# Four message-passing layers on one core: relation masks and shares of the last pass made for 14 groups at once

## The chip, the cores and the metric

The kernel runs on one core of a Trainium2 chip. The metric is the device time of one execution in microseconds (us); lower is better. One launch computes all four layers.

## The reference, cut to what matters

A graph of 12,500 nodes and 200,000 edges (sorted by `dst`) goes through four layers, each followed by a residual and a layer norm over 64 features:

```python
edge_index = jnp.stack([src, dst])
x = _layernorm(x + _L0_gnn_ref(x, edge_index, edge_weight, ...))   # weighted mean of the neighbours, two matrices, unit rows
x = _layernorm(x + _L1_gnn_ref(x, edge_index, edge_attr_64, ...))  # sum of relu(x[src] + edge_attr), two dense layers
x = _layernorm(x + _L2_gnn_ref(x, edge_index, ...))                # sum of [x_i, x_j - x_i] @ W.T, batch norm, leaky relu
x = _layernorm(x + _L3_gnn_ref(x, edge_index, edge_type_8, ...))   # attention, one softmax for each of 8 relations
```

The last layer is the one that the change is about. For each relation r it takes h = x @ W[r], a score for every edge of that relation and for a self loop at every node, a softmax over the edges that enter a node, and adds alpha * h[src] to the node:

```python
e = jax.nn.leaky_relu(s[src] + d[dst], negative_slope=0.2)
e = jnp.where(mask, e, -jnp.inf)
m = jax.ops.segment_max(e, dst, num_segments=N)
w = jnp.where(mask, jnp.exp(e - m[dst]), 0.0)
alpha = w / jax.ops.segment_sum(w, dst, num_segments=N)[dst]
out = out + jax.ops.segment_sum(alpha[:, None] * h[src], dst, num_segments=N) + br
```

## The kernel before, in words

**Groups.** The edges are cut into G = 196 groups of 1024 (128 partitions, S = 8 edges on each). A pass goes over all groups, and in each group GpSimd (POOL) issues eight indirect DMAs (L640, `gather_pass`), one for each of the eight edges of a partition; each fetches 128 rows of a table by the indices in `idx`. There are Q = 4 buffers of `gat` and of `idx`. Passes 0 to 2 (layers 0 to 2) gather 64 values a row from `x`, `x1_d` and `x2_d`; the last pass gathers 72 values from `rel_d`, which holds h and the source scores of every node and relation.

**Sums over the edges of a node.** VectorE (DVE) makes one-hot matrices `oh` (L1370) from each edge's destination, relative to the first node of the group, and TensorE multiplies them with the messages: a product of 128 nodes' sums for a group in PSUM. DVE adds that to `sum_t` at the group's place (`add_up`, and `add_sums` in the last pass, L1704). The place of a group is read from the table `win` by `group_windows`: a load into a register (L294), some arithmetic on registers, and a bound.

**Passes 0 to 2** run in `behind_the_pass`: a device loop of 28 groups a turn, on every engine its own list in program order. `pass0`, `pass1`, `pass2` also do the dense work of a block of 896 nodes behind the gathers, once every 14 groups: `block_of` gives its step j (0 to 13), and each engine has some of its pieces at some j. `s_block` tells that the block's sums are complete, `s_stage` that its operands are laid out, `s_mm` that its products are done, `s_mid` that DVE has taken them.

**The last pass** runs in `behind_the_gather`, in steps t of one group each: steps 0 to 55 are written out, steps 56 to 167 are a device loop of 28 steps a turn, and steps 168 to 227 are written out again. A step t does two things at once, on every engine in this order:

- `look` of group t: DVE makes `toh` (L1669), the 8 relations' mask of its edges, then `oht` (L1677) from the destinations in `drow`; TensorE looks up the destination scores (L1127); DVE multiplies them with `toh` (L1681), reduces (L1685) and adds to `score` (L1687).
- the sums of group a = t - 32 (LAG = 32), whose softmax weights `edge_w` are known by then: SyncE loads its h rows back from `he_d` (`reload`, L512), ScalarE (ACT) multiplies them by the weights into `msg` (`weigh`, L830, eight instructions), DVE lays alpha into the relation's own column of `msg` (`shares`, L1692 and L1694), TensorE makes the sums (`aggregate`, L1135; it waits for `s_msg` and for `s_more`, which `shares` increments), and DVE adds them in the next step (`add_sums`, L1704).

On DVE a step (`look_share_and_scan`) is, in program order: `add_sums` of group a-1 with its load of the group's first node, `shares` of a, the load of the first node of a+1, `look` of t with its own load and, in its middle, the one-hots of a+1 (L1370), and then a piece of the softmax of a chunk of CH = 14 groups, one at each of the 14 steps j of a chunk: copies, compares, scans over 1152 columns (L1711 to L1774), and `weights` (L1779, L1781) at j = 2, which makes `edge_w` of 14 groups and increments `s_alpha`.

On TensorE a step is `look` of t, then `aggregate` of a, then sometimes a piece of the softmax. On ScalarE it is `weigh` of a, then `landed` (store of the gathered rows to `he_d`, L817, and a copy of the source scores, L819), then `free_slot` of t-1, which gives the buffer back. SyncE's queue (`feed`) goes in this order in each step: the reload of a+1 (waits until group a-1 is weighed), the destinations of t+2 (waits until DVE is through with `look` of t), the indices of t+4 (waits for the buffer that `free_slot` gives back). POOL waits for the indices.

**After the last gather** there are 32 more steps without `look`, and then the dense part of the last layer (`dense_io(5)`, `scale_self`, `finish5`).

Of the kernel before, what the change touches and what calls it, by code (L numbers as in the profile page):

```python
# [5 lines left out]
P, S = 128, 8  # L6
# [3 lines left out]
Q = 4  # L10
# [36 lines left out]
def program(nc, x, src_p, dst_p, type_p, weight_p, dst_f, type_f, dst_c, dst_w, type_w, edge_attr, weights, out):  # L47
# [10 lines left out]
    with ExitStack() as ctx:  # L58
# [24 lines left out]
        toh, sel, sel2 = sb("toh", [P, 2, S, R]), sb("sel", [P, S, 2, 3 * R]), sb("sel2", [P, S, 2])  # L83
# [11 lines left out]
        wcols, wrows, wones = sb("wcols", [SG, 6, 2]), sb("wrows", [1, 8, G]), sb("wones", [1, G])  # L95
        wint = sb("wint", [1, 3, G], i32)
# [4 lines left out]
        def part_of(buf, at, *shape):  # L101
            size = 1
            for n in shape:
# [4 lines left out]
        xd = part_of(work, 0, 2, BT, D + 1)  # L108
        ya, yb = part_of(work, 910, BT, D), part_of(work, 1358, BT, D)
# [46 lines left out]
        numbers = p_b[0:P, 1, 512 - W:512]  # L156

# [52 lines left out]
        s_more = sem("s_more")  # L210
# [5 lines left out]
                      s_near, s_scores, s_laid, s_evict, s_leaky, s_gap, s_exp, s_parts, s_back, s_alpha, s_more, s_zero,  # L216
# [457 lines left out]
        def _(act):  # L674
# [49 lines left out]
            def pass0(it, c):  # L724
# [3 lines left out]
                if j == 2:  # L728
                    stage0(it, u, b)
# [33 lines left out]
            def pass2(it, c):  # L763
                j, b, u = block_of(it, c)
                if j == 3:
                    turn2(u, b)
# [55 lines left out]
            def weigh(it, i, lo_a):  # L822
# [98 lines left out]
        def _(pe):  # L921
# [151 lines left out]
            def pass2(it, c):  # L1073
                j, b, u = block_of(it, c)
                if live(c):
                    add_up(2, it, c, D, lambda s: gat[:, c % Q, s, 0:D])
                if j == 2:
                    wait_for(pe, s_act[2], b + 1)
                    wait_for(pe, s_stage[2], b + 1)
                    transposes(2, D + 1, lambda t: xd[:, u, t, :])  # L1080
                if j == 4:
# [8 lines left out]
                    ins.then_inc(s_mm[2], 1)  # L1090

# [163 lines left out]
        def _(dve):  # L1255
# [220 lines left out]
            def pass0(it, c):  # L1476
                j, b, u = block_of(it, c)
                ch.start()
                if live(c):
# [8 lines left out]
                    dve.sem_inc(s_free[q], 1)  # L1488
                if 1 <= c <= 2 * BODY:
# [33 lines left out]
            def pass1(it, c):  # L1523
                j, b, u = block_of(it, c)
                ch.start()
                if live(c):
# [4 lines left out]
                    one_hots(1, it, c)  # L1531
                if 1 <= c <= 2 * BODY:
# [16 lines left out]
            def pass2(it, c):  # L1549
                j, b, u = block_of(it, c)  # L1550
                ch.start()
                if live(c):
                    one_hots(2, it, c)
                if 1 <= c <= 2 * BODY:
                    ins = add_up(2, it, c, D)
                    if j == 1:
# [5 lines left out]
                elif j == 1:  # L1562
                    vec.memset(r1[0:1, 0:1], 0.0).then_inc(s_block, 1)
                if j == 1:
# [6 lines left out]
                if j == 2:  # L1571
# [503 lines left out]
```

## Time and profile before

| | |
|---|---|
| median of 3 runs | 8746.85 us (8745.72 to 8749.44) |
| the profiled execution's own time | 8747.98 us |
| its span, first to last instruction | 8746.1 us |
| busy: POOL, TensorE, DVE, ScalarE | 6086.8, 3639.5, 3074.5, 751.7 us |
| gathers of pass 0, from first to last start | 12.1 to 1983.3 us |
| gathers of passes 1 and 2 | 2016.1 to 5960.8 us |
| gathers of the last pass | 6225.4 to 8313.8 us |
| last `add_sums` of the last pass | 8488.6 us |

The profile is one execution. The busy shares of the page are means over stages with different limits, so the stages are looked at one by one: the gathers' pace in each, then what ended the idle time of POOL, then one step of the last pass on each engine. In a row of the timeline the first number is the start, the second the duration, both in us; in brackets stands how long the engine sat idle before it and what ended that. "issue" is idle time that no wait explains: the engine's sequencer loads registers, computes addresses and branches. Times of the profiled execution are 1.9 us from its own 8747.98 us (what lies around the span).

### The profile page before, as it was taken

Reading aid. Unit: us, or ns where it says so; the run is one execution under the profiler, and the core shown is the slowest. Engines: PE = TensorE matmul, PEld = TensorE weight load, DVE = VectorE, ACT = ScalarE, POOL = GpSimd, SP = SyncE. Lnnn points to the kernel's source line nnn. Section 1 sums busy time; section 2 is a strip of 40 time slices with the busy share of each in tenths; the row PEclk is TensorE's granted clock in tenths of the full one; section 3 lists DMA queues with packets and bytes.
Section 4 is the critical chain, followed back from the end, with each engine's and each line's share of the span. In section 5 each row is a group of like instructions: output and inputs, shape, how many; then the busy total and the mean of one; then the engine's idle time right before and its main releaser. Section 6 shows DMA issues by size and latency. Waiting matters only on the chain.

```text
span 8746.1 us, 85342 instructions
## 1 busy us (share of the span) xinstructions
PE 3639.5 (42%) x17786; PEld 3206.7 (37%) x17787; DVE 3074.5 (35%) x5808; ACT 751.7 (9%) x2319; POOL 6086.8 (70%) x6325
## 2 busy tenths in 40 slices
PE   3333434343434444343333333333314544545466
PEld 2333333333333333333333333332214444444454
DVE  4323233332222222222111111114336555555665
ACT  0000000000000000000000000001102222212230
POOL 6777777776777777776777777772477777767704
PEclk7565565655555655655556565655655665666675
DMA  2111111112222222221111111112534444434421
GB/s 55 30 30 30 30 31 29 31 30 50 55 57 56 56 56 56 58 55 29 28 29 28 29 29 28 29 28 62 170 94 120 118 112 111 115 103 115 122 60 24
DMA packets 573732, 520.89 MB, mean 60 GB/s; under 512 B 355547, under 2 KB 355547, under 8 KB 573344
## 3 DMA queue, kind: packets, MB, share of 16 engines
q0 software_dynamic: 200704, 212.34, 13.2%
q1 hardware_dynamic: 344256, 245.95, 10.4%
q10 hardware_dynamic: 28384, 58.61, 1.8%
q14 instruction: 290, 2.38, 0.1%
q8 instruction: 98, 1.61, 0.1%
HBM read 414.85 MB, written 100.74 MB: 59 GB/s over the span
## 4 chain that ended last, share of the span: by engine, by line
POOL 55%; issue 24%; DVE 11%; DVEq 5%; DMA 2%; PE 2%; POOLq 1%; ACT 0%; SPq 0%; ACTq 0%
POOL gat L640 54%; DVEq L294 2%; DVE oh L1370 2%; DMA rel_d<-sum_t 1%; DVE sel L1681 1%; DVE sel L1685 1%; PE p_b L1135 1%; POOL trip_s L667 1%; POOL trip L667 1%; DVE sum_t L1704 1%; DVE toh L1692 0%; DVEq L1673 0%; DVEq L1677 0%; DVE toh L1669 0%; DVE dtab L1768 0%
## 5 line engine op out<-in xcount | busy, mean ns | idle before, releaser
L640 POOL DMA_INDIRECT gat<-x_d,idx x3136 | 2964.8, 945 | 1012.7 <-issue 1012.7
L1028 PE MATMUL p_all<-oh,msg 128*66 128x128 f32 (+1 forms) x6272 | 1406.2, 418 | 2359.6 <-DVE oh L1370 2359.6
L1028 PEld LDWEIGHTS p_all<-oh,msg 128*66 128x66 f32 (+1 forms) x6272 | 1273.7, 228 | 2495.4 <-issue 2131.0
L640 POOL DMA_INDIRECT gat<-rel_d,idx x1568 | 1534.3, 978 | 818.7 <-issue 738.6
L640 POOL DMA_INDIRECT gat<-in_x,idx x1568 | 1485.6, 947 | 496.1 <-issue 486.9
L1370 DVE SCALAR_TENSOR_TENSOR oh<-dstf,fine_col,p_b 128x512 f32<-128x512 f32 x1578 | 1108.1, 744 | 391.9 <-issue 362.8
L1028 PE MATMUL p_all<-oh,gat 128*64 128x128 f32 x3136 | 700.5, 416 | 1221.7 <-DMA gat<-x_d,idx 1200.4
L1028 PEld LDWEIGHTS p_all<-oh,gat 128*64 128x64 f32 x3136 | 633.5, 224 | 1293.6 <-issue 1094.5
L1135 PE MATMUL p_b<-oh,msg 128*72 128x128 f32 x3136 | 659.9, 398 | 75.5 <-DVE msg L1694 47.4
L1135 PEld LDWEIGHTS p_b<-oh,msg 128*72 128x72 f32 x3136 | 600.0, 225 | 92.8 <-issue 81.0
L1462 DVE TENSOR_TENSOR sum_t<-sum_t,p_all 64x128 f32 (+1 forms) x588 | 162.1, 276 | 1325.1 <-PE p_all L1028 1322.2
L1127 PE MATMUL p_all<-trip_s,oht 128*128 x1616 | 139.4, 237 | 1172.3 <-DVE oht L1677 1171.3
L1530 DVE TENSOR_TENSOR ea<-ea,gat 128x512 f32<-128x512 f32 x196 | 136.3, 696 | 1348.0 <-DMA gat<-x_d,idx 1348.0
L1127 PEld LDWEIGHTS p_all<-trip_s,oht 128*128 128x128 bf16 x1616 | 117.2, 165 | 1223.2 <-issue 1223.2
L830 ACT ACTIVATE msg<-ea,edge_w 128x64 f32<-128x64 f32 x1568 | 395.9, 334 | 1158.8 <-DMA ea<-he_d 1067.1
L1483 DVE COPY msg<-edge_w 128x8 f32 (+1 forms) x196 | 34.7, 177 | 1258.9 <-DMA gat<-in_x,idx 1258.5
L747 ACT ACTIVATE msg<-ea 128x512 f32<-128x512 f32 x196 | 123.3, 629 | 1819.2 <-DVE ea L1530 1819.2
L667 POOL TENSOR_TENSOR trip<-trip 128x1792 f32<-128x1792 f32 (+2 forms) x21 | 50.2, 2390 | 254.2 <-DVEq L1996 251.7
L1677 DVE TENSOR_SCALAR oht<-drow,half_col 128x1024 bf16<-128x1024 int16 x202 | 102.3, 506 | 262.9 <-DVE toh L1669 133.4
L760 ACT ACTIVATE work<-p_all 65x896 f32<-65x896 f32 x14 | 12.8, 913 | 1961.5 <-PE p_all L956 1961.5
L1681 DVE TENSOR_TENSOR sel<-p_all,toh 128x384 f32<-128x384 f32 x202 | 112.7, 558 | 66.8 <-PE p_all L1127 50.0
L1484 DVE TENSOR_TENSOR msg<-gat,edge_w 128x512 f32<-128x512 f32 x196 | 134.4, 686 | 0.0
(273 smaller groups left out, 3215.8 us busy)
## 6 DMA issues: line engine op xcount, KB each, us to landing
he_d<-gat ACTq DMA_DIRECT2D x196, 288.0 KB
ea<-he_d SPq DMA_DIRECT2D x196, 288.0 KB
ea<-in_edge_attr SPq DMA_DIRECT2D x196, 256.0 KB, 2.7
gat<-x_d,idx POOLq DMA_INDIRECT x3136
drow<-dst_d SPq DMA_DIRECT2D x196, 256.0 KB
rel_d<-sum_t SPq DMA_DIRECT2D x14, 2016.0 KB, 7.1
gat<-in_x,idx POOLq DMA_INDIRECT x1568
gat<-rel_d,idx POOLq DMA_INDIRECT x1568
```

The lines of the kernel that those rows point to most:

```text
L294: v = eng.value_load(win[0:1, table, bass.ds(g, 1)], min_val=0, max_val=(NW * G << 16) - 1)
L640: nc.gpsimd.indirect_dma_start(out=gat[:, q, s, 0:width], out_offset=None, in_=table, in_offset=bass.IndirectOffsetOnAxis(ap=idx[:, q, s:s ...
L667: nc.gpsimd.tensor_tensor(v[:, :, 0:width], v[:, :, 0:width], v[:, :, width:2 * width], ALU.add)\
L830: ins = nc.scalar.activation(msg[:, u, s, 0:D], hre[:, u, s, 0:D], ACT.Identity, scale=edge_w[:, bass.ds(a, 1), s])
L1028: ins = nc.tensor.matmul(p_sum[0:width, c % 2, 0:W], lhs(s), oh[:, c % 2, s, :], start=(s == 0), stop=(s == S - 1))
L1127: ins = nc.tensor.matmul(p_sum[:, 0, s * 6 * R:(s + 1) * 6 * R], oht_tile[:, :, s], table, start=True, stop=True)
L1135: ins = nc.tensor.matmul(p_b[0:HROW, 0, 0:W], msg[:, u, s, :], oh[:, u, s, :], start=(s == 0), stop=(s == S - 1))
L1370: return vec.scalar_tensor_tensor(out=oh[:, u, cut, :], in0=bc(dst.unsqueeze(2), P, S // 2, W), scalar=fine_col[0:P, bass.ds(at, 1)], in1= ...
L1462: return vec.tensor_tensor(part, part, p_sum[0:width, (c - 1) % 2, 0:W], ALU.add)
L1484: vec.tensor_tensor(msg[:, c % 2, :, 0:D], gat[:, q, :, 0:D], by_tile(w, D), ALU.mult)\
L1530: vec.tensor_tensor(ea[:, q, :, :], ea[:, q, :, :], gat[:, q, :, 0:D], ALU.add).then_inc(s_pre, 1)
L1681: ch2(vec.tensor_tensor(sel[:, :, :, :].rearrange("p s c (k r) -> p s (c k) r", k=3), p_sum[0:P, 0, 0:S * 6 * R].rearrange("p (s c r) -> p ...
```

## The change

In the last pass `toh` becomes a buffer for 14 groups, filled by one comparison (`own_relations`) at j = 0 of a chunk; the comparison reads the relation numbers from PSUM (`relations`, a part of `numbers`) in place of `rel_col` in SBUF. `shares` goes: `weights` (j = 2) now also makes the mask and the product with alpha for all 14 groups in a new buffer `share` (two sides), and ScalarE copies a group's 64 values from there into `msg` as a ninth instruction of `weigh`. `aggregate` waits for `s_placed` in place of `s_more`; DVE increments it right behind `add_sums`. The group's first node, loaded when its one-hots are made, is kept in a register and used again by `add_sums` two steps later; only the first two steps of a loop turn load it anew.

In passes 0 to 2 some dense pieces move to another step j, and DVE gets waits ahead of `add_up`: in pass 0 for `s_stage` at j = 2, in pass 1 for `s_stage` at j = 3, in pass 2 for `s_mm` at j = 3 and for `s_mid` at j = 5. In pass 2 TensorE's products go ahead of that step's `add_up`. Three small tables of the start (`wrows`, `wones`, `wint`) are laid into buffers that are free then.

```diff
-        toh, sel, sel2 = sb("toh", [P, 2, S, R]), sb("sel", [P, S, 2, 3 * R]), sb("sel2", [P, S, 2])
+        toh, share = sb("toh", [P, CH, S, R]), sb("share", [P, 2, CH, S, R])
+        sel, sel2 = sb("sel", [P, S, 2, 3 * R]), sb("sel2", [P, S, 2])
...
+        relations = p_b[0:P, 1, 512 - W:512 - W + R]
@@ scalar, pass0
-                if j == 2:
+                if j == 1:
                     stage0(it, u, b)
@@ scalar, pass2
-                if j == 3:
+                if j == 1:
                     turn2(u, b)
@@ scalar, weigh
                 for s in range(S):
-                    ins = nc.scalar.activation(msg[:, u, s, 0:D], hre[:, u, s, 0:D], ACT.Identity,
-                                               scale=edge_w[:, bass.ds(a, 1), s])
-                ins.then_inc(s_msg, 1)
+                    nc.scalar.activation(msg[:, u, s, 0:D], hre[:, u, s, 0:D], ACT.Identity,
+                                         scale=edge_w[:, bass.ds(a, 1), s])
+                nc.scalar.activation(msg[:, u, :, D:HROW], share[:, (i - LAG) // CH % 2, lo_a % CH, :, :], ACT.Copy)\
+                    .then_inc(s_msg, 1)
@@ tensor, pass2
-                if live(c):
-                    add_up(2, it, c, D, lambda s: gat[:, c % Q, s, 0:D])
-                if j == 2:
-                    wait_for(pe, s_act[2], b + 1)
-                    wait_for(pe, s_stage[2], b + 1)
-                    transposes(2, D + 1, lambda t: xd[:, u, t, :])
-                if j == 4:
+                if j == 3:
                     wait_for(pe, s_stage[2], b + 2)
                     wait_for(pe, s_mid[2], b + 2)
                     wait_for(pe, s_block, b + (1 + NB))
...
                     ins.then_inc(s_mm[2], 1)
+                if live(c):
+                    add_up(2, it, c, D, lambda s: gat[:, c % Q, s, 0:D])
+                if j == 1:
+                    wait_for(pe, s_act[2], b + 1)
+                    wait_for(pe, s_stage[2], b + 1)
+                    transposes(2, D + 1, lambda t: xd[:, u, t, :])
@@ tensor, aggregate
-                wait_for(pe, s_more, a + 1)
+                wait_for(pe, s_placed, a + 1)
@@ vector, pass0
+                if j == 2:
+                    wait_for(dve, s_stage[0], b + 2)
                 if 1 <= c <= 2 * BODY:
                     ins = add_up(0, it, c, D + 2)
@@ vector, pass1
+                if j == 3:
+                    wait_for(dve, s_stage[1], b + 2)
                 if 1 <= c <= 2 * BODY:
                     ch(add_up(1, it, c, D))
@@ vector, pass2 (s_block at j = 2 for 1, xd at j = 0 for 1, its release at 1 for 2, sum_t back at 4 for 5)
+                if j == 3:
+                    wait_for(dve, s_mm[2], b + 3)
+                if j == 5:
+                    wait_for(dve, s_mid[2], b + 3)
                 if 1 <= c <= 2 * BODY:
                     ins = add_up(2, it, c, D)
...
@@ vector, the last pass
+            def own_relations(to, groups, first):
+
+                kinds = typef[:, bass.ds(first, groups), :].rearrange("p g s -> p (g s)")
+                return vec.tensor_tensor(to.rearrange("p g s r -> p (g s) r"), bc(kinds.unsqueeze(2), P, groups * S, R),
+                                         bc(relations.unsqueeze(1), P, groups * S, R), ALU.is_equal)
+
-            def look(t, u, loaded, meanwhile):
+            def look(t, u, loaded, meanwhile, at_chunk):
 
                 first, cnt, cum = group_windows(dve, 2, t)
-                ch(vec.tensor_tensor(toh[:, 0, :, :], by_tile(of_group(typef, t), R),
-                                     bc(rel_col[0:P, :].unsqueeze(1), P, S, R), ALU.is_equal))
...
-                        bc(toh[:, 0, :, :].unsqueeze(2), P, S, 6, R), ALU.mult))
+                        bc(toh[:, at_chunk, :, :].unsqueeze(2), P, S, 6, R), ALU.mult))
...
-            def shares(a, u):
-                ch(vec.tensor_tensor(toh[:, 1, :, :], by_tile(of_group(typef, a), R),
-                                     bc(rel_col[0:P, :].unsqueeze(1), P, S, R), ALU.is_equal))
-                vec.tensor_tensor(msg[:, u, :, D:HROW], toh[:, 1, :, :], by_tile(of_group(edge_w, a), R), ALU.mult)\
-                    .then_inc(s_more, 1)
...
-            def weights(k):
+            def weights(k, side):
...
-                vec.tensor_tensor(edge_w[:, bass.ds(k * CH, CH), :], grouped(p_a[0:P, 1, 0:S * CH]), grouped(rec[:, :]),
-                                  ALU.mult).then_inc(s_alpha, 1)
+                ch(vec.tensor_tensor(edge_w[:, bass.ds(k * CH, CH), :], grouped(p_a[0:P, 1, 0:S * CH]), grouped(rec[:, :]),
+                                     ALU.mult))
+                each = lambda v: v.rearrange("p g s r -> p (g s) r")
+                alpha = edge_w[:, bass.ds(k * CH, CH), :].rearrange("p g s -> p (g s)")
+                ch(own_relations(share[:, side, :, :, :], CH, k * CH))
+                vec.tensor_tensor(each(share[:, side, :, :, :]), each(share[:, side, :, :, :]),
+                                  bc(alpha.unsqueeze(2), P, CH * S, R), ALU.mult).then_inc(s_alpha, 1)
                 wait_for(dve, s_alpha, k + 1)
@@ vector, look_share_and_scan
+                fresh = i < 2 and (not isinstance(it, int) or t >= G - BODY)
                 if lo_a >= 1:
-                    add_sums(a - 1, within(group_windows(dve, 0, a - 1)[0], (NP - 1) // FW))
-                if lo_a >= 0:
-                    shares(a, u)
+                    if fresh:
+                        at_group[(i - LAG - 1) % BODY] = within(group_windows(dve, 0, a - 1)[0], (NP - 1) // FW)
+                    add_sums(a - 1, at_group[(i - LAG - 1) % BODY])
+                if 0 <= lo_a < G:
+                    dve.sem_inc(s_placed, 1)
+                k, j = chunk_of(it, i)
+                if j == 0 and lo < G:
+                    ch(own_relations(toh, CH, t))
                 ahead = lambda: None
                 if 0 <= lo_a + 1 < G:
                     at = within(group_windows(dve, 0, a + 1)[0], (NP - 1) // FW)
+                    at_group[(i - LAG + 1) % BODY] = at
                     ahead = lambda: one_hot(a + 1, 1 - u, at)
```

## Rows read from the trace of the kernel before

**Rows 1.** The page's chain of work that ended last, by engine
```profile
POOL 55%; issue 24%; DVE 11%; DVEq 5%; DMA 2%; PE 2%; POOLq 1%; ACT 0%; SPq 0%; ACTq 0%
```

**Rows 2.** POOL's groups by line: busy us, mean ns | idle before, what ended it
```profile
L640 POOL DMA_INDIRECT gat<-x_d,idx x3136 | 2964.8, 945 | 1012.7 <-issue 1012.7
L640 POOL DMA_INDIRECT gat<-rel_d,idx x1568 | 1534.3, 978 | 818.7 <-issue 738.6 <-DMA idx<-key_d 80.1
```

**Rows 3.** L640 by stretch: window, us, POOL busy (instructions), PEclk, DMA share, GB/s
```profile
6250.00:6570.00 320.00, 242.28 (x256) 0.51 0.39 94
6600.00:6800.00 200.00, 152.45 (x157) 0.59 0.49 119
7200.00:7600.00 400.00, 285.38 (x292) 0.59 0.43 110
7600.00:7900.00 300.00, 205.29 (x209) 0.65 0.41 108
8110.00:8310.00 200.00, 152.52 (x156) 0.59 0.47 120
```

**Rows 4.** Passes 0, 2: PE, PEld, DVE, ACT, POOL busy (instructions), PEclk, DMA
```profile
400.00:600.00 200.00, 75.97 (x355) 69.64 (x355) 62.55 (x132) 2.67 (x5) 151.22 (x161) 0.57 0.16 31
...
4400.00:4600.00 200.00, 75.69 (x335) 66.76 (x335) 36.00 (x66) 0.91 (x1) 150.96 (x161) 0.58 0.16 29
```

**Rows 5.** Timeline of DVE, one step of the device loop
```profile
7281.43 0.28 DVE L1704 TENSOR_TENSOR sum_t<-sum_t,p_b 72x128 f32 x1
7281.85 0.23 DVE L1692 TENSOR_TENSOR toh<-typef,rel_col 128x64 f32<-128x64 f32 x1
7282.20 0.23 DVE L1694 TENSOR_TENSOR msg<-toh,edge_w 128x64 f32<-128x64 f32 x1
7283.77 0.23 DVE L1669 TENSOR_TENSOR toh<-typef,rel_col 128x64 f32<-128x64 f32 x1 [1.34 <-issue]
7284.94 0.49 DVE L1677 TENSOR_SCALAR oht<-drow,half_col 128x1024 bf16<-128x1024 int16 x1 [0.94 <-DVE toh L1669]
...
7288.26 0.19 DVE L1687 TENSOR_TENSOR trip<-trip,sel 128x16 f32 x1
...
7292.11 0.28 DVE L1704 TENSOR_TENSOR sum_t<-sum_t,p_b 72x128 f32 x1 [1.23 <-issue]
```

**Rows 6.** Timeline of ACT, then of PE, in the same step
```profile
7285.20 0.81 ACT L830 ACTIVATE msg<-ea,edge_w 128x64 f32<-128x64 f32 x3
7285.91 0.20 ACT L819 ACTIVATE trip<-gat 128x8 f32 x1
...
7286.92 3.33 PE L1135 MATMUL p_b<-oh,msg 128*72 128x128 f32 x16 [0.24 <-issue]
```

**Rows 7.** DVE's groups by shape, 6990 to 7600 us
```profile
L1745 DVE TENSOR_TENSOR work<-work 112x1024 f32<-112x1024 f32 x4 | 5.0, 1244 | 2.2 <-DVE trip L1687 2.2
...
L1711 DVE COPY xs<-trip 128x896 f32 x4 | 4.3, 1085 | 2.7 <-DVE trip L1687 2.7
```

**Rows 8.** Timeline of a gather beside a DVE operation on 1152 columns
```profile
6861.09 1.36 DVE L1734 TENSOR_TENSOR work<-work 112x1152 f32<-112x1152 f32 x1
6861.24 2.02 POOL L640 DMA_INDIRECT gat<-rel_d,idx  x1 [0.30 <-issue]
6863.57 0.94 POOL L640 DMA_INDIRECT gat<-rel_d,idx  x1 [0.30 <-issue]
```

**Rows 9.** Lines L640 and L1704 alone: counts, min/median/max ns, first and last start
```profile
L640 POOL DMA_INDIRECT gat<-rel_d,idx x1568: 938/944/2532, 6225.4 to 8313.8; - x196
...
L1704 DVE TENSOR_TENSOR sum_t<-sum_t,p_b x196: 274/282/285, 6574.3 to 8488.6; 72x128 f32 x196
```

**Rows 10.** Timeline of a late step without `look`
```profile
8450.26 0.28 DVE L1704 TENSOR_TENSOR sum_t<-sum_t,p_b 72x128 f32 x1 [0.33 <-PE p_b L1135]
8450.57 0.22 DVE L1692 TENSOR_TENSOR toh<-typef,rel_col 128x64 f32<-128x64 f32 x1
...
8451.20 1.94 PE L1135 MATMUL p_b<-oh,msg 128*72 128x128 f32 x16 [1.25 <-DVE msg L1694]
8451.71 1.41 DVE L1370 SCALAR_TENSOR_TENSOR oh<-dstf,fine_col,p_b 128x512 f32<-128x512 f32 x2 [0.65 <-issue]
...
8453.45 0.28 DVE L1704 TENSOR_TENSOR sum_t<-sum_t,p_b 72x128 f32 x1 [0.34 <-PE p_b L1135]
```

More of the change, by code:

```diff
@@ L94, in program @@
         ends_g, ends_i = sb("ends_g", [SG, 2, 2]), sb("ends_i", [SG, 4, 2], i32)
-        wcols, wrows, wones = sb("wcols", [SG, 6, 2]), sb("wrows", [1, 8, G]), sb("wones", [1, G])
-        wint = sb("wint", [1, 3, G], i32)
+        wcols = sb("wcols", [SG, 6, 2])
         xs, xt = sb("xs", [128, 2, BT, D]), sb("xt", [128, 2, BC])
@@ L108, in program @@
         xd = part_of(work, 0, 2, BT, D + 1)
+        once = ea[0:1, :, :, :].rearrange("p q s d -> p (q s d)")
+        wrows, wones = once[:, 0:8 * G].rearrange("p (c g) -> p c g", c=8), once[:, 8 * G:9 * G]
+        wint = drow[0:1, :, :].rearrange("p u e -> p (u e)").bitcast(i32)[:, 0:3 * G].rearrange("p (c g) -> p c g", c=3)
         ya, yb = part_of(work, 910, BT, D), part_of(work, 1358, BT, D)
@@ L209, in program @@
         s_sd, s_block, s_redo, s_go = sem("s_sd"), sem("s_block"), sem("s_redo"), sem("s_go")
-        s_more = sem("s_more")
+        s_placed = sem("s_placed")
         s_self = sem("s_self")
@@ L215, in program @@
                       *s_oh[3], *s_oh[5], *s_agg, *s_sum.values(), s_scan_copy, *s_drow, s_drused, s_shifted,
-                      s_near, s_scores, s_laid, s_evict, s_leaky, s_gap, s_exp, s_parts, s_back, s_alpha, s_more, s_zero,
+                      s_near, s_scores, s_laid, s_evict, s_leaky, s_gap, s_exp, s_parts, s_back, s_alpha, s_placed, s_zero,
                       *s_xs, *s_xfree, *s_tr.values(), *s_stage.values(), *s_mid.values(), *s_act.values(), *s_mm,
@@ L1561, in pass2 @@
                     dve.sem_inc(s_free[(c - 1) % Q], 1)
-                elif j == 1:
+                elif j == 2:
                     vec.memset(r1[0:1, 0:1], 0.0).then_inc(s_block, 1)
-                if j == 1:
+                if j == 0:
                     loaded(2, it, c, u)
@@ L1570, in pass2 @@
                         .then_inc(s_act[2], 1)
-                if j == 2:
+                if j == 1:
                     wait_for(dve, s_act[2], b + 1)
                     dve.sem_inc(s_xfree[2], 1)
-                if j == 5:
-                    wait_for(dve, s_mm[2], b + 3)
+                if j == 4:
                     vec.tensor_copy(sum_t[0:D, nodes(b, HB)], p_a[0:D, 0, 0:HB])
@@ L1795, in look_share_and_scan @@
                     at = within(group_windows(dve, 0, a + 1)[0], (NP - 1) // FW)
+                    at_group[(i - LAG + 1) % BODY] = at
                     ahead = lambda: one_hot(a + 1, 1 - u, at)
                 if lo < G:
-                    look(dve.snap(t) if not isinstance(it, int) else t, u, it * (8 * BODY) + 16 * (i // 2 + 1), ahead)
+                    look(dve.snap(t) if not isinstance(it, int) else t, u, it * (8 * BODY) + 16 * (i // 2 + 1), ahead, j)
                 else:
@@ L1802, in look_share_and_scan @@
                 if 2 * CH <= lo < G + 2 * CH:
-                    for at_step, piece in ((0, own_sums), (2, weights)):
-                        if j == at_step:
-                            piece(k - 1)
+                    if j == 0:
+                        own_sums(k - 1)
+                    if j == 2:
+                        weights(k - 1, (i // CH - 2) % 2)
                 if CH <= lo < G + CH:
@@ L1948, in _ @@
                 dve.wait_ge(s_table, 4)
+                ch.start()
+                ch(vec.tensor_copy(numbers, iota[0:P, :]))
                 with dve.Fori(0, G // 2) as it:
@@ L1951, in _ @@
                         ch.start()
-                        look(dve.snap(it * 2 + u), u, it * 16 + 16, lambda: None)
+                        t = dve.snap(it * 2 + u)
+                        ch(own_relations(toh[:, 0:1, :, :], 1, t))
+                        look(t, u, it * 16 + 16, lambda: None, 0)
                 vec.memset(r1[:, :], 0.0).then_inc(s_sum[4], 1)
```

2 lines of the change are left out of this document (1 added, 1 removed).

## The prediction

> **What bounds the kernel now.** I read the chain of waits first: POOL and "issue", which here is mostly POOL between two gathers, hold 79% of it [rows 1]. So the kernel lives from the pace of the gathers, and DVE, TensorE and ScalarE matter only where they break that pace or where no gather is left. Then I compared the gathers of the passes [rows 2]: in passes 1 and 2 one takes 945 ns and POOL waits for nothing but its own issue; in the last pass one takes 978 ns, and 80.1 us are waits for indices, "DMA idx<-key_d". Somebody gives the index buffers back too late there.
>
> Who, the windows tell [rows 3]. A window counts the gathers at both edges, so I take half a one off: eight gathers (a group) take 10.02 us at the start of the pass, 10.22 us at 6600 to 6800, 10.98 us at 7200 to 7600, 11.51 us at 7600 to 7900, and 10.29 us at the end. The first, second and last stretch are the steps that are written out; the slow ones are the device loop. The gathers are the same there, so the slow stretches follow DVE's step. The timeline shows why [rows 5]: from one `add_sums` to the next are 10.68 us (7281.43 to 7292.11), and DVE is hardly ever waiting for another engine; its gaps are "issue" (1.34 and 1.23 us, the loads of a group's first node) and its own last result. Other steps carry a scan or more and are longer. TensorE begins `aggregate` 5.5 us into the step and is through at 8.8 us; ScalarE has weighed the group 0.9 us before that begins [rows 5, 6].
>
> In passes 0 to 2 it is otherwise: 161 gathers in 200 us, 9.97 us a group, DVE busy for 63 and 36 of 200 us [rows 4]. There POOL alone sets the time.
>
> **What leaves DVE's step.** `shares`: L1692 starts 0.42 us after `add_sums`, L1694 0.35 us after L1692, and the two loads behind it cannot be issued before; without them they start 0.35 us earlier. The mask L1669: 0.23 us, and the operation behind it waits for its result, so 0.25 us. The load ahead of `add_sums`: the gap before L1669 holds two loads (1.34 us), the gap before L1370 in a late step one (0.65 us), so a load is 0.69 us. Together 1.29 us a step, 18.1 us in 14 steps [rows 5, 10].
>
> **What comes to DVE.** Three operations on 128x896 per 14 steps, one at j = 0 and two at j = 2. No row has this form; 128x896 copied takes 1085 ns, and 112x1024 of two operands 1244 ns, 1089 ns for 896 columns [rows 7]. I take 1.1 us plus 0.07 us for the wait on each result: 3.5 us per 14 steps. Upper end: twice that (a broadcast operand from PSUM might be slow), 7.0 us; lower end: the 1.1 us alone, as the columns have to be streamed.
>
> So DVE's mean step falls by (18.1 - 3.5) / 14 = 1.04 us (0.79 at the upper end): 10.98 to 9.94 us, and 11.51 to 10.47 us in the worst stretch. Without DVE in the way POOL needs 10.22 to 10.29 us, mean 10.26 us. DVE gets ahead, by 0.3 us a step, except in the worst stretch, which has some groups with a second `look` window; 26 groups there at 0.2 us are 5 us of waits that I leave in.
>
> **Gathers of the last pass.** 34 groups at 10.02 us and 162 at 10.26 us are 2003 us, the first slow gather adds 1.6 us [rows 9], the remaining waits 5 us. To this comes a collision [rows 8]: a gather that meets DVE's 1.36 us operation on two SBUF operands took 2.02 us for 0.94. The new product of mask and alpha is of that kind, with 1.1 us. Bounds: 0 if it never meets one, 1.1 us for each of 14. I take 0.5 us each, 7 us, since most such operations meet a gather at some point of its 1.25 us. Sum 2017 us, against 2089 us from first start to last end [rows 9]: 72 us less.
>
> Of the products' 7 us one rule says something else. The Trainium skill (SBUF — State Buffer, "Who interferes with whom") has a DVE instruction with two SBUF inputs hold the read port that it shares with GpSimd for the whole instruction, against a GpSimd instruction that reads SBUF, and infers that making descriptors for a DMA needs only the write side, so that a `tensor_tensor` does not stall it. By the inference the 7 us would be 0 and the time 8651 us; by the lock taken in full it would be 15 us, and 8666 us. The trace speaks for the lock: the gather ended 0.81 us after the DVE operation [rows 8].
>
> **The steps after the last gather** now take 174.8 us, 8313.8 to 8488.6 [rows 9]. The last fifteen are alike, 3.19 us each [rows 10]: `add_sums` frees the bank, L1692 and L1694 follow, and TensorE starts 0.94 us after `add_sums` on "DVE msg L1694". With `s_placed` right behind `add_sums` (0.31 us) it starts after about 0.45 us: 0.49 us less, 7 us in all. What is late next is ScalarE, whose weighing gets a ninth instruction. Its price: 0.20 us, the 128x8 copy, to 0.27 us, one of the three L830 that take 0.81 us [rows 6]; I take 0.25 us. A group is weighed two steps ahead, so it stays hidden while a step is over 2.5 us. The seventeen steps before that have softmax pieces; there the missing `shares` give 0.25 us each and the missing load 0.65 us in about half, 10 us, less 3 us for the two `weights` steps, partly under TensorE. DVE also enters this part 4 us less late. Together 18 us.
>
> **In the gather steps ScalarE's ninth instruction costs nothing:** it is covered by the 0.9 us between the end of weighing and `aggregate`; if that cover goes (`aggregate` moves 0.6 us earlier in the step), the loop still has the 0.3 us that are left. Behind it on ScalarE stand the store and `free_slot`; 0.25 us there is little against three buffers of 10 us.
>
> **Passes 0 to 2, priced at nothing.** In pass 0 DVE waits at j = 2 for ScalarE's two copies, which start at j = 1, a whole gather time (9.97 us) before; in pass 1 for an operation of its own from the step before; in pass 2 for two products that TensorE now does ahead of the sum, and for DVE's own copies. Behind DVE stand its `add_up` and, in pass 2, the return of a gather buffer, which POOL misses only after three more groups, 30 us. The cover is DVE's idle 70%; if it were gone, every wait would stand in the gathers. The moved pieces issue no DMA, and the queues of SyncE and POOL keep their order. The tables of the start are the same work at another place.
>
> **Sum.** 72 + 18 = 90 us off the profiled execution's own 8747.98 us gives 8658 us; that execution is 1.1 us above the median of the runs, 8746.85 us, which is nothing beside the rest. I predict **8658 us**.
>
> **Rivals.** *DVE stays the pace* (0.16): a part of the 1.04 us is not on the path, because TensorE's softmax pieces end the step or the loads hide behind a piece that nobody waits for. At 10.75 us a group in the 112 groups of the loop, now about 11.1, 39 us go there, and with the 18 us behind the gathers the time is 8691 us. For it: many gaps before L1704 end with a piece's last operation running on. Against it: the written-out steps reach 10.22 us with the same pieces.
>
> *The loop is held by another ring* (0.08): indices and reloads stand in one SyncE queue, each behind the wait for the other, so POOL's index waits stay though DVE is faster. Then only the 18 us are left: 8730 us. Against it: the written-out steps have the same queue and no such waits.
>
> *Slower, by the waits in passes 0 and 2* (0.06): the 28 waits ahead of `add_up`, with the buffer's return behind them in pass 2, stop the gathers. They must cost over 90 / 28 = 3.2 us each to bring the time above that of before; at 5 us each it is 8798 us. For it: these passes are 68% of the time, and any hold there counts in full. Against it: no gather of those passes is waiting [rows 4].
>
> *It doesn't do what it says* (0.05): ScalarE's ninth instruction holds `s_msg` back by as much as DVE gives, within 0.2% of 8747 us.
>
> **How the numbers follow.** Forecast 0.65. Its own bounds: products at 0 and no left-over waits, 8646 us; three operations at the upper end, products at 15 us, and TensorE's granted clock on its lower level in the late steps (3.33 us for 1.94 us [rows 6, 10], 1.4 us in 15 steps, 21 us), some 8700 us. With the first rival inside, 8635 to 8705 us leaves out 2 in 10. 0.2%, 17.5 us, is about what a measurement of this kernel can tell from no change. Faster by more 0.89 (forecast, the first rival and the second, whose 8730 is at the edge), within it 0.05, slower 0.06.
>
> **What would show it.** Right: index waits of the last pass from 80 us to under 30; 292 gathers at 7200 to 7600 become about 310; the last gather starts near 8242; no L1669, L1692 in the step; `add_sums` follow each other by 2.7 us at the end. Wrong: the last gathers of passes 0 and 2 start later than 1983.3 and 5960.8 us (the third rival); DVE still full in the loop (the first); index waits as before (the second); gathers beside the new product over 2 us (the port).

## The result and the profile after

The changed kernel takes **8640.68 us** (median of 6 runs, 8639.12 to 8644.29) against 8746.28 us for the kernel before in the same comparison (6 runs, 8739.5 to 8752.81): a ratio of 0.9879, 95% interval 0.9867 to 0.9892. The prediction was 8658 us, 8635 to 8705 us. The profiled run took 8643.3 us, its span is 8641.4 us.

The page's chain of work that ended last, by engine:

```profile
POOL 63%; issue 24%; DVE 6%; DMA 3%; DVEq 1%; PE 1%; POOLq 1%; ACT 0%; SPq 0%; ACTq 0%
```

POOL has gained eight points, and DVE and its queue have lost nine [rows 1]. POOL's groups by line (busy us, mean ns | idle before, what ended it):

```profile
L644 POOL DMA_INDIRECT gat<-x_d,idx x3136 | 2966.9, 946 | 1013.0 <-issue 1013.0
L644 POOL DMA_INDIRECT gat<-rel_d,idx x1568 | 1533.8, 978 | 741.8 <-issue 733.2 <-DMA idx<-key_d 8.5
```

The waits for indices in the last pass went from 80.1 to 8.5 us, and those 8.5 us are 28 ordinary pauses of 0.30 us; the gathers themselves are as long as before [rows 2]. The windows, line L644 by stretch (window, us, POOL busy (instructions), PEclk, DMA share, GB/s):

```profile
6250.00:6570.00 320.00, 242.42 (x255) 0.52 0.40 94
6600.00:6800.00 200.00, 152.16 (x158) 0.66 0.47 118
7200.00:7600.00 400.00, 305.53 (x311) 0.62 0.48 121
7600.00:7900.00 300.00, 228.68 (x235) 0.63 0.46 120
```

The device loop now holds 311 gathers where 292 stood, and 235 where 209 stood [rows 3]: eight gathers take 10.31 and 10.23 us there (half a gather off for the edges), the pace of the written-out steps. The lines of the gathers and of `add_sums` alone:

```profile
L644 POOL DMA_INDIRECT gat<-x_d,idx x3136: 940/944/1462, 2015.1 to 5962.2; - x196
L644 POOL DMA_INDIRECT gat<-in_x,idx x1568: 938/944/2282, 11.5 to 1982.3; - x196
L644 POOL DMA_INDIRECT gat<-rel_d,idx x1568: 940/944/2536, 6227.3 to 8237.7; - x196
...
L1714 DVE TENSOR_TENSOR sum_t<-sum_t,p_b x196: 274/283/284, 6575.0 to 8383.5; 72x128 f32 x196
```

Passes 0 to 2 end where they ended, within 1.4 us. The last gather starts 76.1 us earlier and the last `add_sums` 105.1 us earlier [rows 9]; behind that nothing changes (257.5 us to the end of the span before, 257.9 us now). So the gain stands in two places: among the gathers of the last pass, and in the steps behind the last of them. A DVE timeline of the device loop shows the first:

```profile
7271.16 1.09 DVE L1681 TENSOR_TENSOR share<-typef,p_b 128x896 f32<-128x896 f32 x1
7272.28 1.09 DVE L1796 TENSOR_TENSOR share<-share,edge_w 128x896 f32<-128x896 f32 x1
7273.96 0.28 DVE L1714 TENSOR_TENSOR sum_t<-sum_t,p_b 72x128 f32 x1 [0.59 <-DVE share L1796]
7276.98 0.49 DVE L1693 TENSOR_SCALAR oht<-drow,half_col 128x1024 bf16<-128x1024 int16 x1 [2.74 <-remote]
...
7284.89 0.28 DVE L1714 TENSOR_TENSOR sum_t<-sum_t,p_b 72x128 f32 x1 [0.50 <-DVE work L1734]
```

No 128x64 mask stands between `add_sums` and `oht`, and the gap ahead of `add_sums` is 0.50 to 0.59 us where it was 1.23 us [rows 5]. The 2.74 us ahead of `oht` hold the two loads of the step (1.34 us in the kernel before [rows 5]). "remote" is a releaser that the profile doesn't name, and it isn't the gathered rows: ScalarE's copy of their source scores, for which `look` waits, was through at 7274.90 us. How near DVE is to the gathers shows in the time from that copy to `oht`. Its median over steps 84 to 111 is 10.27 us in the kernel before and 1.15 us in the changed one; 0.72 us is the least there, as `oht` then starts as soon as the scores are in. In steps 140 to 167, the last turn of the loop, the median is still 7.89 us (10.79 us before), but POOL no longer waits.

Why DVE's lateness reached POOL shows in SyncE's queue, which loads a step's destinations and behind them the indices. Its waits from 7200 to 7600 us (us in total, times, longest), in the kernel before and then in the changed one:

```profile
SPq L246 <- DVEq L1688: 328.4, 37, 10.8
...
SPq L250 <- DVEq L1704: 165.9, 38, 8.1
SPq L250 <- ACTq L816: 155.6, 38, 6.1
```

L1688 and L1704 are the point behind `look` where DVE gives the destinations' buffer back, L816 is `free_slot` on ScalarE. Before, the queue stood behind DVE for 328.4 of 400 us, and the index loads stood there with it; now it waits about as long for the gathers' buffers.

The prices of the new operations, DVE's groups by shape from 6990 to 7600 us:

```profile
L1796 DVE TENSOR_TENSOR share<-share,edge_w 128x896 f32<-128x896 f32 x4 | 4.4, 1093 | 0.1
L1681 DVE TENSOR_TENSOR toh<-typef,p_b 128x896 f32<-128x896 f32 x4 | 4.4, 1088 | 1.0 <-DVE sum_t L1714 1.0
```

They were taken at 1.1 us, and the comparison with its broadcast operand in PSUM is no slower than the product on two SBUF operands. ScalarE's ninth instruction, by line and shape, is 240 ns where 0.25 us was taken, and nothing waits ahead of it:

```profile
L836 ACT ACTIVATE msg<-share 128x64 f32<-128x64 f32 x196 | 47.0, 240 | 0.0
```

The second place, a timeline of a late step without `look`:

```profile
8351.69 0.28 DVE L1714 TENSOR_TENSOR sum_t<-sum_t,p_b 72x128 f32 x1
8352.17 1.94 PE L1140 MATMUL p_b<-oh,msg 128*72 128x128 f32 x16 [0.67 <-DVEq L1810]
8352.97 1.40 DVE L1375 SCALAR_TENSOR_TENSOR oh<-dstf,fine_col,p_b 128x512 f32<-128x512 f32 x2 [1.00 <-DVE sum_t L1714]
...
8354.29 0.28 DVE L1714 TENSOR_TENSOR sum_t<-sum_t,p_b 72x128 f32 x1
```

TensorE starts 0.48 us after `add_sums`, released by DVE's queue (L1810, `s_placed`), where it took 0.94 us; `add_sums` follows 2.12 us after that start, where it took 2.25 us. Together 2.60 us a step for 3.19 us [rows 10]. TensorE's clock is not the reason: the sixteen products take 1.94 us in both kernels.

### The profile page after: what moved, and what is told of

Same layout as the page of the kernel before. It is cut to its first block, busy times and chain, and to the rows that moved or that the text cites. A ratio compares the mean times of both kernels' runs of the same rounds, so it can differ in the third digit from the quotient of the medians.

```text
span 8641.4 us, 84308 instructions
## 1 busy us (share of the span) xinstructions
PE 3621.8 (42%) x17786; PEld 3191.5 (37%) x17787; DVE 2986.4 (35%) x5262; ACT 789.9 (9%) x2515; POOL 6088.2 (70%) x6325
## 3 DMA queue, kind: packets, MB, share of 16 engines
q1 hardware_dynamic: 344256, 245.95, 10.4%
## 4 chain that ended last, share of the span: by engine, by line
POOL 63%; issue 24%; DVE 6%; DMA 3%; DVEq 1%; PE 1%; POOLq 1%; ACT 0%; SPq 0%; ACTq 0%
POOL gat L644 62%; DMA rel_d<-sum_t 1%; DVE oh L1375 1%; DVEq L298 1%; DMA idx<-key_d 1%; DMA gat<-rel_d,idx 1%; POOL trip_s L671 1%; POOL trip L671 1%; PE p_b L1140 0%; DVE trip_s L2017 0%; POOLq L250 0%; DVE trip L2017 0%; DVE sel L1697 0%; DVE sel L1701 0%; DVE sum_t L1714 0%
## 5 line engine op out<-in xcount | busy, mean ns | idle before, releaser
L644 POOL DMA_INDIRECT gat<-x_d,idx x3136 | 2966.9, 946 | 1013.0 <-issue 1013.0
L644 POOL DMA_INDIRECT gat<-rel_d,idx x1568 | 1533.8, 978 | 741.8 <-issue 733.2
L644 POOL DMA_INDIRECT gat<-in_x,idx x1568 | 1485.3, 947 | 495.3 <-issue 486.2
L1488 DVE COPY msg<-edge_w 128x8 f32 (+1 forms) x196 | 34.7, 177 | 1258.7 <-DMA gat<-in_x,idx 1258.3
L1693 DVE TENSOR_SCALAR oht<-drow,half_col 128x1024 bf16<-128x1024 int16 x202 | 102.7, 509 | 610.1 <-remote 589.2
L1697 DVE TENSOR_TENSOR sel<-p_all,toh 128x384 f32<-128x384 f32 x202 | 112.6, 558 | 64.9 <-PE p_all L1132 47.9
```

What stands on the lines that cost most here:

```text
L644: nc.gpsimd.indirect_dma_start(out=gat[:, q, s, 0:width], out_offset=None, in_=table, in_offset=bass.IndirectOffsetOnAxis(ap=idx[:, q, s:s ...
L1697: ch2(vec.tensor_tensor(sel[:, :, :, :].rearrange("p s c (k r) -> p s (c k) r", k=3), p_sum[0:P, 0, 0:S * 6 * R].rearrange("p (s c r) -> p ...
```

## The experiments

All ratios are against the kernel before on the same chip. It took 8753.69 us beside the first four kernels and 8757.45 us beside the last four, so their microseconds don't compare with 8640.68 us, but their ratios do. The table is worked out from the starts and ends of each profiled execution. "Gathers" is the first start to the last end of the last pass; "waits" is what the pauses between them have beyond the ordinary 0.30 us; then the time from the last gather's start to the 164th `add_sums`, over the next seventeen, and over the last fifteen.

| kernel | ratio [95%] | gathers | waits | to the 164th | seventeen | fifteen |
|---|---|---|---|---|---|---|
| before | 1 | 2089.4 | 77.6 | 26.3 | 100.6 | 47.9 |
| after | 0.9879 [0.9867, 0.9892] | 2011.3 | 0.2 | 15.9 | 90.3 | 39.6 |
| moves_only | 0.9993 [0.9984, 1.0002] | 2082.7 | 75.4 | 26.0 | 102.1 | 47.9 |
| load_once_only | 0.9916 [0.9902, 0.9929] | 2035.8 | 24.2 | 16.3 | 92.2 | 47.8 |
| mask_only | 0.9961 [0.9947, 0.9975] | 2054.5 | 55.9 | 24.5 | 102.7 | 47.9 |
| share_only | 0.9953 [0.9940, 0.9967] | 2060.3 | 48.5 | 21.7 | 101.8 | 43.4 |
| after_load_twice | 0.9925 [0.9911, 0.9938] | 2036.5 | 20.9 | 17.2 | 100.4 | 44.1 |
| after_sbuf_numbers | 0.9889 [0.9874, 0.9904] | 2023.1 | 0.3 | 15.9 | 92.3 | 39.6 |
| after_tenth | 0.9881 [0.9866, 0.9896] | 2011.3 | 0.1 | 15.9 | 91.7 | 39.6 |
| after_no_moves | 0.9883 [0.9868, 0.9898] | 2015.1 | 0.3 | 15.9 | 89.5 | 40.1 |

**moves_only: the kernel before with the pieces of passes 0 and 2 moved and the waits ahead of `add_up`.**

```diff
-                if j == 2:
+                if j == 1:
                     stage0(it, u, b)
...
+                if j == 3:
+                    wait_for(dve, s_mm[2], b + 3)
+                if j == 5:
+                    wait_for(dve, s_mid[2], b + 3)
                 if 1 <= c <= 2 * BODY:
                     ins = add_up(2, it, c, D)
```

> The kernel before with nothing but the moved pieces and the new waits of passes 0 to 2. Theory (they stand under gathers that never wait): 8746 us, within 5 us of before; last gathers of passes 0 and 2 start at 1983 and 5961 us as before. Rival (the waits hold the gathers): 28 waits at 3 to 5 us, 8830 to 8890 us. Second rival (these moves bring a part of the measured 106 us): 8720 us or less.

Measured 8748.0 us (8741.84 to 8753.09), no difference from no change. The last gathers of passes 0 and 2 start at 1985.4 and 5968.1 us, 2 and 7 us later than expected; but kernels that leave these passes alone (load_once_only, mask_only, share_only) have them at 1984.7 to 1986.1 and 5965.4 to 5966.0 us. That is the third rival's own kernel. It has 56 waits, 14 each in passes 0 and 1 and 28 in pass 2, and not the 28 that the rival counted; they cost nothing that can be told from the difference between runs.

**load_once_only: the kernel before, and the first node kept in a register.**

```diff
+                fresh = i < 2 and (not isinstance(it, int) or t >= G - BODY)
                 if lo_a >= 1:
-                    add_sums(a - 1, within(group_windows(dve, 0, a - 1)[0], (NP - 1) // FW))
+                    if fresh:
+                        at_group[(i - LAG - 1) % BODY] = within(group_windows(dve, 0, a - 1)[0], (NP - 1) // FW)
+                    add_sums(a - 1, at_group[(i - LAG - 1) % BODY])
```

> The kernel before with the group's first node kept in a register for add_sums, nothing else. Theory (DVE's step paces the device loop, a load is 0.69 us of it, and the loop was 0.69 us a step behind the gathers): index waits of the last pass from 80 to under 30 us, 65 us less in the gathers, 16 us less behind them, 8665 us. Rival (indices and reloads in SyncE's queue hold the loop): index waits stay at 70 to 80 us, 8735 us.

Measured 8679.37 us (8675.26 to 8683.53). DVE's timeline in the loop:

```profile
7274.58 0.28 DVE L1704 TENSOR_TENSOR sum_t<-sum_t,p_b 72x128 f32 x1 [0.59 <-DVE ea L1713]
...
7276.95 0.23 DVE L1669 TENSOR_TENSOR toh<-typef,rel_col 128x64 f32<-128x64 f32 x1 [1.37 <-issue]
```

POOL's group of the last pass, by line, in the same kernel:

```profile
L640 POOL DMA_INDIRECT gat<-rel_d,idx x1568 | 1534.1, 978 | 762.3 <-issue 727.6 <-DMA idx<-key_d 34.7
```

The gap ahead of `add_sums` falls to 0.59 us, by 0.64 us; the two loads ahead of L1669 stay (1.37 us). This load alone takes away more than half of the index waits, and 10.0 and 8.4 us behind the gathers: it is the largest of the three parts. The first rival, that it hides behind a piece that nobody waits for, falls, and so does the second, that the queue of indices and reloads holds the loop by itself. The theory expected more of it in the gathers, 65 us where 54 us came and index waits under 30 us where 34.7 us stayed, and a little less behind them, 16 us for 18 us.

**mask_only: the kernel before, and the mask of `look` made for 14 groups at j = 0.**

```diff
-                ch(vec.tensor_tensor(toh[:, 0, :, :], by_tile(of_group(typef, t), R),
-                                     bc(rel_col[0:P, :].unsqueeze(1), P, S, R), ALU.is_equal))
...
+                if j == 0 and lo < G:
+                    ch(own_relations(toh, CH, t))
```

> The kernel before with look's relation masks made for 14 groups at once, nothing else. Theory (0.25 us less a step, 1.17 us more per 14 steps, 0.17 us a step net): 19 us less in the gathers, 2 us behind them, 8725 us; index waits near 60 us. Rival (the mask ran under a wait for other engines): 8746 us.

Measured 8717.99 us (8715.19 to 8726.46). DVE's timeline in the loop:

```profile
7276.32 0.23 DVE L1702 TENSOR_TENSOR msg<-toh,edge_w 128x64 f32<-128x64 f32 x1
7278.68 0.48 DVE L1685 TENSOR_SCALAR oht<-drow,half_col 128x1024 bf16<-128x1024 int16 x1 [2.12 <-issue]
```

POOL's group of the last pass:

```profile
L644 POOL DMA_INDIRECT gat<-rel_d,idx x1568 | 1521.1, 970 | 796.5 <-issue 740.3 <-DMA idx<-key_d 56.3
```

From the product of `shares` to `oht` are 2.36 us, where 2.74 us stood [rows 5]: the mask is worth 0.38 us a step, not 0.25 us. 22 us of the gain are waits, near the 19 us expected; another 13 us are gathers that collided less (970 ns mean for 978), which nobody forecast. 123 gathers took over 0.98 us there where 141 did before. The shifted phase that the last section shows can do that; that it did is not shown, and it may not come again.

**share_only: the kernel before, and `shares` replaced by `weights` and ScalarE's copy.**

```diff
+                nc.scalar.activation(msg[:, u, :, D:HROW], share[:, (i - LAG) // CH % 2, lo_a % CH, :, :], ACT.Copy)\
+                    .then_inc(s_msg, 1)
...
-                if lo_a >= 0:
-                    shares(a, u)
+                if 0 <= lo_a < G:
+                    dve.sem_inc(s_placed, 1)
```

> The kernel before with the shares made for 14 groups in weights and laid into the messages by ScalarE, nothing else. Theory (0.35 us less a step, 2.34 us more per 14 steps, 0.18 us net): 20 us less in the gathers; behind them TensorE starts 0.45 us after add_sums for 0.94, 11 us less: 8715 us. Rival (ScalarE's ninth instruction holds the messages back): 8740 us or more, and TensorE waits for ScalarE ahead of aggregate in most steps.

Measured 8713.39 us (8709.93 to 8716.34). The waits of TensorE from 6600 to 8200 us (us in total, times, longest):

```profile
PE p_all L1132 <- DVE oht L1688: 768.3, 154, 9.7
...
PE p_b L1140 <- ACT msg L836: 2.7, 11, 0.4
```

The timeline of a late step of the same kernel:

```profile
8447.14 0.28 DVE L1709 TENSOR_TENSOR sum_t<-sum_t,p_b 72x128 f32 x1
...
8447.63 1.94 PE L1140 MATMUL p_b<-oh,msg 128*72 128x128 f32 x16 [0.80 <-DVEq L1802]
8448.77 1.41 DVE L1375 SCALAR_TENSOR_TENSOR oh<-dstf,fine_col,p_b 128x512 f32<-128x512 f32 x2 [1.35 <-issue]
...
8450.10 0.28 DVE L1709 TENSOR_TENSOR sum_t<-sum_t,p_b 72x128 f32 x1
```

The ninth instruction holds TensorE for 2.7 us in all: the last rival falls. DVE's timeline in the loop:

```profile
7285.37 0.28 DVE L1709 TENSOR_TENSOR sum_t<-sum_t,p_b 72x128 f32 x1 [1.23 <-issue]
7287.33 0.22 DVE L1680 TENSOR_TENSOR toh<-typef,rel_col 128x64 f32<-128x64 f32 x1 [1.67 <-issue]
```

From `add_sums` to the mask are 1.96 us where 2.34 us stood [rows 5]: without the shares the step is 0.38 us shorter, for 0.35 us predicted. In the late step TensorE starts 0.49 us after `add_sums`, near the 0.45 us predicted, but the step falls only to 2.96 us, since DVE's loads (1.35 us) and one-hots now end it. The theory expected 20 us less in the gathers and 11 us behind them; it came to 29 and 8 us. With the load alone these steps stay at 3.19 us, since TensorE waits for L1694. Only the two edits together give 2.60 us.

**after_load_twice: the changed kernel, with the first node loaded anew in every step.**

```diff
-                fresh = i < 2 and (not isinstance(it, int) or t >= G - BODY)
+                fresh = True
```

> The changed kernel with the group's first node loaded anew in every step, as before; masks and shares stay made for 14 groups. Theory (DVE's step sets the loop until it is shorter than the gathers; the masks and shares alone took 22 and 29 of the 78 us of waits): about 27 us of index waits come back, and some 19 us behind the last gather: 8687 us. Rival (masks and shares alone would have done, the loads are under cover): 8641 us and no index waits.

Measured 8688.8 us (8674.87 to 8695.93). POOL's group:

```profile
L644 POOL DMA_INDIRECT gat<-rel_d,idx x1568 | 1538.2, 981 | 760.1 <-issue 728.8 <-DMA idx<-key_d 31.4
```

Against the changed kernel the gathers take 25.2 us more (20.7 us of them waits), the steps behind them 15.9 us more: 41 us, and the ratios differ by 0.0046, 40 us. The load is worth 74 us alone (0.0084), 40 us when the masks have gone as well.

**after_sbuf_numbers: the changed kernel, with the masks' comparison reading the relation numbers from SBUF.**

```diff
-                                         bc(relations.unsqueeze(1), P, groups * S, R), ALU.is_equal)
+                                         bc(rel_col[0:P, :].unsqueeze(1), P, groups * S, R), ALU.is_equal)
```

> The changed kernel with the relation numbers of the mask read from SBUF in place of PSUM, so that 28 more operations on 128x896 have two SBUF inputs. Theory (such an operation holds a gather that starts beside it; the 14 products of the changed kernel held 6 gathers for 2.9 us in all): 6 to 14 us more, 8647 to 8655 us, gathers beside the mask take up to 2 us; the operations themselves still take 1.09 us. Rival (a DVE operation of two tensors does not hold the making of descriptors): 8641 us, and no gather beside a mask is over 1.2 us.

Measured 8660.25 us (8659.66 to 8665.92); the intervals of its ratio and of the changed kernel's overlap, so by the time alone it is open. A timeline of DVE and POOL at such a mask:

```profile
7256.28 1.09 DVE L1681 TENSOR_TENSOR toh<-typef,rel_col 128x896 f32<-128x896 f32 x1 [0.24 <-DVE sum_t L1714]
7256.76 1.43 POOL L644 DMA_INDIRECT gat<-rel_d,idx  x1 [0.30 <-issue]
```

In the changed kernel, the timeline of DVE and POOL at a product, and then at a mask and the product behind it:

```profile
7420.89 0.95 POOL L644 DMA_INDIRECT gat<-rel_d,idx  x1 [0.30 <-issue]
7420.94 1.09 DVE L1796 TENSOR_TENSOR share<-share,edge_w 128x896 f32<-128x896 f32 x1
...
7992.98 1.09 DVE L1681 TENSOR_TENSOR share<-typef,p_b 128x896 f32<-128x896 f32 x1
7993.25 0.94 POOL L644 DMA_INDIRECT gat<-rel_d,idx  x1 [0.30 <-issue]
7994.11 1.09 DVE L1796 TENSOR_TENSOR share<-share,edge_w 128x896 f32<-128x896 f32 x1
7994.50 1.51 POOL L644 DMA_INDIRECT gat<-rel_d,idx  x1 [0.30 <-issue]
```

With both operands in SBUF, the gather that starts 0.48 us into the mask takes 1.43 us and ends 0.82 us after it. With one operand in PSUM, the gather that starts 0.27 us into the mask takes its 0.94 us. The product, on two SBUF operands, holds the gather that starts 0.39 us into it (1.51 us), and not the one that started 0.05 us before it (0.95 us). Over the last pass, of the gathers that start inside such an operation and over 0.13 us before its end, the mask with its operand in SBUF holds 17 of 17, until 0.82 us after its end, 9.0 us in all; with its operand in PSUM it holds none of 16. The operation itself keeps its 1.09 us.

**after_tenth: the changed kernel, with a tenth instruction in `weigh` that copies the shares to a spare buffer.**

```diff
+                nc.scalar.activation(spare[:, u, :, :], share[:, (i - LAG) // CH % 2, lo_a % CH, :, :], ACT.Copy)
```

> The changed kernel with the share copied once more by ScalarE, to a buffer that nobody reads, ahead of the ninth instruction of weigh. Theory (ScalarE's ninth instruction is covered, in the last steps by 0.44 us of waiting for TensorE): 8641 us, within 3 us. Rival (it stands on the path behind the last gather): 0.24 us in each of 32 steps, 8649 us.

Measured 8652.6 us (8637.62 to 8653.21), ratio 0.9881. The late step:

```profile
8350.37 0.24 ACT L837 ACTIVATE spare<-share 128x64 f32<-128x64 f32 x1
...
8351.04 2.02 ACT L835 ACTIVATE msg<-ea,edge_w 128x64 f32<-128x64 f32 x8 [0.29 <-PE p_b L1142]
8351.12 0.28 DVE L1716 TENSOR_TENSOR sum_t<-sum_t,p_b 72x128 f32 x1
...
8353.73 0.28 DVE L1716 TENSOR_TENSOR sum_t<-sum_t,p_b 72x128 f32 x1
```

The extra copy takes up ScalarE's slack (0.29 us ahead of the next weighing, 0.43 us in the changed kernel), and `add_sums` still follow each other by 2.61 us. ScalarE's ninth instruction is covered there, with room. The seventeen steps before are 1.4 us longer than in the changed kernel, within what these steps differ among kernels with the same step on ScalarE (89.5 to 92.3 us).

**after_no_moves: the changed kernel, with passes 0 to 2 as before.** The edit is that of moves_only, turned round.

> The changed kernel with passes 0 to 2 as before: the moved pieces back, without the new waits. Theory: 8641 us, within 5 us. Rival (the moves took some microseconds, as the run of them alone read 0.9993 of before): 8647 us.

Measured 8654.21 us (8652.09 to 8656.95), ratio 0.9883. Its gathers, by line (min/median/max ns, first and last start):

```profile
L644 POOL DMA_INDIRECT gat<-x_d,idx x3136: 941/947/1467, 2019.8 to 5970.9; - x196
...
L644 POOL DMA_INDIRECT gat<-rel_d,idx x1568: 941/947/2532, 6233.4 to 8247.6; - x196
```

So the moves brought nothing that can be measured, either way. The gain is in the last pass.

## Why the prediction was right, and where it was off

**The cause held.** DVE's step set the pace of the loop; with a shorter step the index waits went, and the gathers fell to POOL's own pace. Each of the three edits to the step shortens the time when done alone, and each takes away waits (table). DVE gets ahead of the gathers in most of the loop. The weak place is the one that was forecast, the steps with a second `look` window: three of them (134, 136 and 139) and the turn behind them put DVE 17.2 us behind ScalarE's copy at step 140. It makes that good only slowly, but of the 5 us of waits allowed for it none came.

**Gathers: 72 us predicted, 78 us measured** (2089.4 to 2011.3 us). 5 us were left for waits that didn't remain (0.2 us), and the products' collisions came to 2.9 us for 7 us, six gathers held. Against these 9 us the rest was taken 4 us too short: 2.5 us of it is the start, where not one gather but the first four are slow, 4.1 us for 1.6 us in both kernels. So the two errors partly cancel.

**The term that was mis-sized is the steps behind the last gather: 18 us predicted, 29 us measured** (174.8 to 145.8 us), and most of what the forecast missed is there. DVE was to enter them 4 us less late and enters them 10.4 us less late (26.3 to 15.9 us): before, it ran behind to the end, and in the last step of the pass its `oht` started 17.9 us after the last gather's end, now 7.1 us. The seventeen heavy steps gave 10.3 us for 7. The load alone gives 8.4 us, and 10.1 us go when it is put back: at 0.64 us each that is 13 to 16 of the seventeen steps, not half. The shares' 0.25 us a step, less `weights`, gave nothing there alone (101.8 us for 100.6). The fifteen late steps gave 8.3 us for 7, and the reason given was only half of it: `s_placed` alone gives 4.5 us, and it takes the load's removal for the rest.

**Sizes inside the step.** The mask was worth 0.38 us for 0.25, the load 0.64 us for 0.69, the shares 0.38 us for 0.35. The parts don't add up: the ratios of load, mask and share alone make 0.0084 + 0.0039 + 0.0047, 149 us of 8746 us, and together they give 106 us. Of the 43 us between, 26 us are waits: those that the three take alone, 53, 22 and 29 us, are more than the 78 us that there were, and the floor under the gathers stops the rest. Another 13 us are the gathers that collided less in mask_only, which is luck of that run as far as is known. The prediction had that floor (9.94 us for DVE, 10.26 us for POOL), and rightly priced the gathers by it and not by the sum of the savings.

**Nothing in passes 0 to 2, nothing from ScalarE**: moves_only and after_no_moves bear out the first, share_only and after_tenth the second.

**The port.** The trace bears out the lock and not the inference that the prediction weighed. The Trainium skill (SBUF — State Buffer, "Who interferes with whom") has a DVE instruction with two SBUF inputs contend with a GpSimd instruction that reads SBUF, and one with at most one SBUF input, outside the 2-port modes, not; the held and the free masks, 17 of 17 and none of 16, agree. Its inference that a `tensor_tensor` leaves the making of descriptors alone does not agree for these gathers, which read their indices from SBUF: of those that started inside such a product, over 0.13 us before its end, all but one were held, 6 of 7, and 12 of 12 in after_no_moves; the one had started 0.01 us into it. Whether the reading of the indices or the making of the descriptors is held, no run tells apart. Nor is the full 1.1 us a product right, the 15 us of the other reading, as a gather that has begun is not stopped.

## What to carry to other kernels

Where two engines take turns at setting the pace, price the saving against the other's floor in that stage: edits that save 149 us one by one gave 106 us here. Look separately at the steps behind the last transfer, where there is no such floor; there, too, the parts don't simply add: in the last fifteen steps one edit gave nothing alone, another 4.5 us, and both 8.3 us. A register loaded twice for the same value can be the dearest part of a change: 0.64 us stood ahead of an operation of 0.28 us.

## What the runs showed of the hardware that I had not expected

**A collision depends on phase.** A gather that starts while DVE works on two SBUF operands of 128x896 ends 0.81 to 0.82 us after that operation; one that started before it, or within 0.01 us of its start, takes its ordinary 0.94 us. So a gather loses what is left of the operation less 0.13 us, and, spread evenly over the 1.24 us from one gather to the next, an operation of 1.09 us costs (1.09 - 0.13)² / (2 x 1.24) = 0.37 us on average. The hold goes one way: the product that starts 0.05 us into a gather keeps its 1.09 us. For the twelve products that meet gathers that is 4.5 us; the runs had 2.9 us in the changed kernel and 8.0 us in after_no_moves, with the same products. A difference of a few us between two such kernels can be that alone. All gathers of the last pass together lose some 54 us to being longer than 944 ns, before as after (1568 of them at a mean of 978 ns), so most of what is held is held by operations that the change left alone.

**The gathers' own length differs between executions.** Their median is 944 ns in the changed kernel's profile and 947 ns in those of after_no_moves and after_sbuf_numbers, in all passes, which for the 6272 gathers is 19 us; their last passes start at 6233.4 and 6236.3 us for 6227.3 us. What sets it stays open. It is why the readings above were taken inside the last pass, where 3 ns a gather are 5 us.

**A turn of the device loop costs DVE some 3 us.** In the kernel before (DVE's timeline, the first step of a turn) the gap ahead of `add_sums` is 4.51 us where an ordinary one is 1.23 us; it is 4.49 and 4.62 us at the next two turns:

```profile
7118.57 0.28 DVE L1704 TENSOR_TENSOR sum_t<-sum_t,p_b 72x128 f32 x1 [4.51 <-issue]
```

In the changed kernel such a gap is 4.62 us (before 7099.56 us), but POOL no longer pauses for it (0.2 us of waits in all). No experiment took it apart.
